# Running the last stage of a batch in pieces inside the FFN rounds of the next batch

### Which function is being tuned?

```python
xn = layernorm(x)
s = attention_16_heads(xn)            # softmax(q k / sqrt(8)) v, W_out
z = xn
for _ in range(2):                    # the two "FFN rounds"
    n = rmsnorm(z, norm_w)
    cw = combine_weights(n)           # top 2 of 4 groups, top 1 of 2 experts in each
    y = einsum("tef,edf->ted", silu(einsum("td,efd->tef", n, w1)), w2)
    z = z + einsum("ted,te->td", y, cw)
x = x + s * silu(z)

xn = layernorm(x)                     # from here on: the "last stage"
m = 5 * sigmoid(xn @ W_mag.T + b_mag); phi = phases * position * 0.01
r, i, a = cumsum(m*xn*cos(phi)), cumsum(m*xn*sin(phi)), cumsum(m)
rr, ri = rotate(r / sqrt(a), i / sqrt(a), by=phi + xn @ W_q.T + b_q)
c = layernorm(concat([xn*cos(phi), xn*sin(phi), rr, ri])) * ln_g + ln_b
s = xn + gelu(c @ W1.T + b1) @ W2.T + b2
y = einsum("etw,ewd->etd", relu(xn @ v1)**2, v2)      # 8 experts
g = silu(einsum("etd,te->td", y, top2_of_sigmoid(xn @ router_w.T)))
x = x + s * g
```

### What was edited?

The last stage of batch b is cut into pieces, `late(b, q)`, one or none for each engine at each of 32 points q; a point is one first-product chunk of an FFN round of batch b+1. After the last batch all pieces run one after the other. The first and second products of the FFN rounds now take turns in the two banks of `ps_u`, in the fixed order `x_order`; `ps_m` and `ps_y` belong to the last stage, and four banks to the score units. Experts start when their two chunks are there, `hid` becomes a ring of 6, and ScalarE weights 6 of 8 experts instead of 5. Norm, q, k, transposes and first router of the next batch are made in the attention, on `ps_y`. The filler matmuls (`keep_busy`) are gone. In the last stage the squares of the hidden values go from GpSimd and VectorE to ScalarE, ScalarE weights 6 experts instead of 4, and the mean and mean square of the context come from matmuls with one column of their own.

```diff
+        turn, x_order = {}, []
+        for loop in range(LOOPS):
+            x_order += [("zT", loop, 0), ("lg", loop, 0)] if loop else []
+            for c in range(C0):
+                x_order.append(("u", loop, c))
+                if c % 2 and c >= 3:
+                    x_order.append(("y", loop, (c - 3) // 2))
+                if loop and c == 7:
+                    x_order.append(("mpt", loop, 0))
+            x_order.append(("y", loop, E0 - 1))
+        for n, what in enumerate(x_order):
+            turn[what] = n
+        def x_of(*what):
+            return x_bank[turn[what] % 2]
+        FIRST_AT, RELU_AT = (7, 8, 9, 10, 13, 14, 17, 18), (8, 9, 10, 11, 14, 15, 18, 19)
+        SECOND_AT, WEIGHT_AT = (11, 12, 15, 16, 19, 20, 21, 22), (12, 13, 16, 17, 20, 21)
+        STATS_AT, HIDDEN_AT, GT_AT, MLP_AT = 23, (24, 25), (28, 29), 30
+        SHARE_AT, TURNS_AT, UNIT_AT = (22, 23), 10, 13
...
+                if b:
+                    store(b - 1)
+                shift(b, 1)
                 if b + 1 < B:
-                    stack(True)
-
-                e.wait_ge(w.out_ok, of.out_ok + 1)
-                e.dma_start(out[b:b + 1].rearrange("o (t p) d -> p (o t) d", p=P), outb[:, :, :]).then_inc(stored, 16)
-
+                    parts_out(b + 1)
+                    stack(b + 1)
+            store(B - 1)
...
+            def late(b, q):
+                d, more = per_batch[b], b + 1 < B
+                if q == 0:
+                    e.wait_ge(w.o_ok, d.o_ok + 4)
+                    e.wait_ge(w.on_ok, d.on_ok + 3)
+                    transposed(lambda t: o_sb[:, t * P:(t + 1) * P], into(ps_m), ident, w.oN_ps)
+                elif q == 1:
+                    e.wait_ge(w.on_ok, d.on_ok + 4)
+                    transposed(lambda t: on[:, t, :, :].rearrange("p g k -> p (g k)"), into(ps_m), ident, w.onT_ps)
+                elif q == 2:
+                    e.wait_ge(w.hT_ok, d.hT_ok + 1)
+                    if more:
+                        e.wait_ge(w.lg_ok, per_batch[b + 1].lg_ok + 1)
+                    for t in range(NT):
+                        i = e.matmul(ps_y[:, t * P:(t + 1) * P], hT[:, t * P:(t + 1) * P], wo, start=True, stop=True)
+                    i.then_inc(w.att_ps, 1)
+                elif q == 4:
+                    e.wait_ge(w.yn_ok, d.yn_ok + NT)
+                    transposed(lambda t: yn[:, t, :], into(ps_m), ident, w.ynT_ps)
+                elif q == 5:
+                    e.wait_ge(w.yT_ok, d.yT_ok + 1)
+                    for t in range(NT):
+                        i = e.matmul(ps_m[:, t * E1:(t + 1) * E1], yT[:, t * P:(t + 1) * P], wr1,
+                                     start=True, stop=True)
+                    i.then_inc(w.lg1_ps, 1)
+                    e.wait_ge(w.x1_ok, d.x1_ok + 1)
+                    e.matmul(ps_y[:, :], w_mag, yT[:, :], start=True, stop=True).then_inc(w.mq_ps, 1)
+                elif q == 6:
+                    e.wait_ge(w.sg_in, d.sg_in + 1)
+                    e.matmul(ps_m[:, :], w_q, yT[:, :], start=True, stop=True).then_inc(w.mq_ps, 1)
+                elif q in FIRST_AT:
+                    i = FIRST_AT.index(q)
+                    if i == 0:
+                        e.wait_ge(w.hi2_ok, d.hi2_ok + 1)
+                        e.wait_ge(w.tg_ok, d.tg_ok + 1)
+                    elif i == 1:
+                        e.wait_ge(w.ph_ok, d.ph_ok + 1)
+                    elif i < 4:
+                        e.wait_ge(w.r_ok, d.r_ok + i - 1)
+                    else:
+                        e.wait_ge(w.yc2_ok, d.yc2_ok + i - 3)
+                    f32r_product(ps_m[:, :] if i % 2 else ps_y[:, :], v1_hi, v1_lo, i, y_hi, y_lo,
+                                 w.lo2_ok if i == 0 else None, d.lo2_ok + 1, w.f_ps)
+                elif q in SECOND_AT:
+                    ex = SECOND_AT.index(q)
+                    e.wait_ge(w.a_ok, d.a_ok + ex + 1)
+                    if ex < 6:
+                        e.wait_ge(w.r_ok, d.r_ok + ex + 3)
+                    else:
+                        e.wait_ge(w.yc2_ok, d.yc2_ok + ex - 1)
+                    bank = ps_m if ex % 2 else ps_y
+                    for t in range(NT):
+                        i = e.matmul(bank[:, t * P:(t + 1) * P], fr[:, ex % 4, t * P:(t + 1) * P], v2_sb[:, ex, :],
+                                     start=True, stop=True)
+                    i.then_inc(w.y2_ps, 1)
+                elif q == STATS_AT:
+                    e.wait_ge(w.share_ok, d.share_ok + 1)
+                    e.wait_ge(w.c01_ok, d.c01_ok + 2)
+                    e.wait_ge(w.sq_ok, d.sq_ok + 2)
+                    for t in range(NT):
+                        for c in range(2):
+                            e.matmul(ps_y[:, 2 * t + 1:2 * t + 2], squares[:, c, t * P:(t + 1) * P], mean_col[:, :],
+                                     start=c == 0, stop=c == 1)
+                    e.wait_ge(w.ri_ok, d.ri_ok + 2)
+                    for t in range(NT):
+                        for c in range(CTX):
+                            i = e.matmul(ps_y[:, 2 * t:2 * t + 1], ctxt[:, c, t * P:(t + 1) * P], mean_col[:, :],
+                                         start=c == 0, stop=c == CTX - 1)
+                    i.then_inc(w.st_ps, 1)
+                elif q in HIDDEN_AT:
+                    half = HIDDEN_AT.index(q)
+                    if half:
+                        e.wait_ge(w.var_ok, d.var_ok + 1)
+                    else:
+                        e.wait_ge(w.share_ok, d.share_ok + 2)
+                    bank = ps_y if half else ps_m
+                    for t in range(2 * half, 2 * half + 2):
+                        for c in range(CTX):
+                            i = e.matmul(bank[:, t % 2 * G1:(t % 2 + 1) * G1], ctxt[:, c, t * P:(t + 1) * P],
+                                         w1g[:, c, :], start=c == 0, stop=c == CTX - 1)
+                    i.then_inc(w.g_ps, 1)
+                elif q in GT_AT:
+                    c = GT_AT.index(q)
+                    e.wait_ge(w.ga_ok, d.ga_ok + NT)
+                    e.wait_ge(w.ge_ok, d.ge_ok + NT)
+                    transposed(lambda t: ga[:, t, c * P:(c + 1) * P], into(ps_y if c else ps_m), ident, w.gT_ps)
+                elif q == MLP_AT:
+                    e.wait_ge(w.gT_ok, d.gT_ok + 2)
+                    for t in range(NT):
+                        for c in range(2):
+                            i = e.matmul(ps_m[:, t * P:(t + 1) * P], gT[:, c, t * P:(t + 1) * P], w2m[:, c, :],
+                                         start=c == 0, stop=c == 1)
+                    i.then_inc(w.mlp_ps, 1)
...
+                def bank_free(*what):
+                    n = turn[what]
+                    if n < 2:
+                        if b:
+                            e.wait_ge(w.o_ok, of.o_ok - 1 + n)
+                        return
+                    kind, loop, m = x_order[n - 2]
+                    if kind == "u":
+                        e.wait_ge(w.h_ok, of.h_ok + C0 * loop + m + 1)
+                    elif kind == "y" and m < ACT_EXPERTS:
+                        e.wait_ge(w.yc_ok, of.yc_ok + ACT_EXPERTS * loop + m + 1)
+                    elif kind == "y":
+                        e.wait_ge(w.z_ok, of.z_ok + NT * ((E0 - ACT_EXPERTS) * loop + m - ACT_EXPERTS + 1))
...
+                def chunk(loop, c):
+                    bank_free("u", loop, c)
+                    if c == 0:
+                        e.wait_ge(w.hi_ok, of.hi_ok + loop + 1)
+                    f32r_product(x_of("u", loop, c), w1_hi, w1_lo, c, x_hi, x_lo, w.lo_ok if c == 0 else None,
+                                 of.lo_ok + loop + 1, w.u_ps)
+                def expert(loop, ex):
+                    bank_free("y", loop, ex)
+                    e.wait_ge(w.h_ok, of.h_ok + C0 * loop + 2 * ex + 2)
+                    bank = x_of("y", loop, ex)
+                    for t in range(NT):
+                        for c in range(2):
+                            m = 2 * ex + c
+                            i = e.matmul(bank[:, t * P:(t + 1) * P], hid[:, m % RING, t * P:(t + 1) * P], w2_sb[:, m, :],
+                                         start=c == 0, stop=c == 1)
+                    i.then_inc(w.y_ps, 1)
...
+                def unit(n):
+                    if n >= 2:
+                        e.wait_ge(w.max_ok, of.max_ok + n - 1)
+                    elif n:
+                        e.wait_ge(w.v_ok, of.v_ok + 1)
+                    else:
+                        e.wait_ge(w.stack_in, of.stack_in + 16 * STACK_DMAS)
+                    j, t = n // NT, n % NT
+                    for half in range(2):
...
+                    for c in range(C0):
+                        q = C0 * loop + c
+                        chunk(loop, c)
+                        if q == 1:
+                            v_product()
+                        if c % 2 and c >= 3:
+                            expert(loop, (c - 3) // 2)
+                        if loop and c == 7:
```

(137 more changed lines are left out.)

1103 lines of the change are left out of this document (490 added, 613 removed).

### What does the profiler show before the change?

One profiled execution on the slowest core, in us unless ns is written; L12 is line 12 of the kernel. 1 busy time (PEld: TensorE's weight loads), 2 busy tenths in 40 slices (PEclk: granted clock), 3 DMA queues, 4 the chain that ended last, 5 costly groups with the idle time before them and its releaser, 6 DMA issues.

```text
span 1386.1 us, 19267 instructions
## 1 busy us (share of the span) xinstructions
PE 1196.8 (86%) x7180; PEld 794.9 (57%) x7180; DVE 931.7 (67%) x1997; ACT 747.0 (54%) x1306; POOL 398.9 (29%) x318
## 2 busy tenths in 40 slices
PE   3799869988799887998879988899879998799876
PEld 2574457634677256772667626675366754577445
DVE  7674588736787376872778629785397845887357
ACT  2446644476344854349543584536745466444763
POOL 3111271114511144210532207122171122711134
PEclk8999999999899997999989999899999999899998
DMA  4200020000200003000030000200011000200000
GB/s 174 45 3 2 0 71 16 2 3 1 71 17 2 2 1 85 3 1 3 0 85 3 3 0 23 63 2 2 1 45 41 3 2 1 70 9 2 3 1 8
DMA packets 19172, 30.11 MB, mean 22 GB/s; under 512 B 1812, under 2 KB 16533, under 8 KB 17237
## 3 DMA queue, kind: packets, MB, share of 16 engines
q1 hardware_dynamic: 19080, 28.89, 7.1%
HBM read 20.07 MB, written 8.81 MB: 21 GB/s over the span
## 4 chain that ended last, share of the span: by engine, by line
PE 52%; DVE 23%; ACT 17%; issue 3%; POOL 3%; DMA 1%; SPq 1%; POOLq 0%; DVEq 0%; ACTq 0%
ACT probs L764 11%; PE ps_y L437 11%; PE ps_m L437 8%; PE ps_s L394 6%; PE ps_u L413 4%; PE ps_u L417 3%; PE ps_u L414 3%; DVE inv L1248 2%; PE ps_u L546 2%; PE ps_m L352 2%; PE ps_u L377 2%; PE ps_u L672 1%; DVE mem L1245 1%; POOL rstd_n L837 1%; ACT part_y L710 1%
## 5 line engine op out<-in xcount | busy, mean ns | idle before, releaser
L1128 DVE TENSOR_REDUCE smax<-ps_s 128x2 f32<-128x1024 f32 x256 | 312.1, 1224 | 76.7 <-PE ps_s L394 76.3
L764 ACT ACTIVATE probs<-ps_s 128x1024 f32<-128x1024 f32 x256 | 242.2, 1024 | 23.5 <-PE ps_s L531 22.2
L869 POOL TENSOR_TENSOR z<-z,part_y 128x512 f32<-128x512 f32 x80 | 101.4, 1267 | 473.6 <-ACT part_y L710 473.6
L747 ACT ACTIVATE hid<-ps_u 128x512 f32<-128x512 f32 x176 | 105.2, 598 | 76.0 <-PE ps_u L417 67.2
L546 PE MATMUL ps_u<-probs,v_aug 128*32 128x512 f32 x1024 | 136.4, 605 | 7.1 <-ACT probs L764 7.1
L437 PE MATMUL ps_y<-w_sb,hid 128*128 128x128 f32 x1024 | 140.3, 284 | 0.0
L437 PEld LDWEIGHTS ps_y<-w_sb,hid 128*128 128x128 f32 x1024 | 122.2, 191 | 19.9 <-issue 19.9
L437 PE MATMUL ps_m<-w_sb,hid 128*128 128x128 f32 x896 | 124.7, 285 | 0.0
L531 PE MATMUL ps_s<-q_st,k_st 64*128 64x512 bf16 x512 | 94.2, 385 | 33.3 <-ACT probs L764 28.2
L437 PEld LDWEIGHTS ps_m<-w_sb,hid 128*128 128x128 f32 x896 | 107.3, 191 | 18.0 <-issue 16.3
L531 PEld LDWEIGHTS ps_s<-q_st,k_st 64*128 64x128 bf16 x512 | 22.4, 93 | 144.8 <-ACT probs L764 141.3
(11 more groups left out here) (261 smaller groups left out, 2323.3 us busy)
## 6 DMA issues: line engine op xcount, KB each, us to landing
scr_q<-parts SPq DMA_DIRECT2D x8, 384.0 KB, 2.5
scr_k<-parts SPq DMA_DIRECT2D x8, 384.0 KB, 2.5
q_st<-scr_q SPq DMA_DIRECT2D x16, 192.0 KB
k_st<-scr_k SPq DMA_DIRECT2D x16, 192.0 KB
x_next<-in_x SPq DMA_DIRECT2D x8, 256.0 KB, 3.0
q_st<-scr_q SPq DMA_DIRECT2D x16, 128.0 KB
k_st<-scr_k SPq DMA_DIRECT2D x16, 128.0 KB
out<-outb SPq DMA_DIRECT2D x8, 256.0 KB, 2.5
```

Source lines behind the costliest of these rows:

```text
L747: a(hid[:, i, :], u_bank(loop, i), ACT.Silu).then_inc(w.h_ok, 1)
L764: a(probs[:, v % 2, 2 * pair:2 * pair + 2, :], ps_s[:, 2 * pair:2 * pair + 2, :], ACT.Exp, scale=float(HD) ** -0.5).then_inc(w.p_ok, 1)
L869: link_in = e.tensor_tensor(dst[:, :, :], dst[:, :, :], part_y[:, n % 2], ALU.add)
L1128: e.tensor_reduce(smax[:, t, first:first + 3:2], ps_s[:, bank:bank + 2, :], AX.X, ALU.max).then_inc(w.max_ok, 1)
```

### How long did it take before?

| | before |
|---|---|
| time, median of three runs | 1387.56 us |
| the profiled execution: its own time, its span | 1387.9 us, 1386.1 us |
| TensorE busy, share | 1196.8 us, 86% |
| VectorE busy, share | 931.7 us, 67% |
| ScalarE busy, share | 747.0 us, 54% |
| GpSimd busy, share | 398.9 us, 29% |
| mean granted TensorE clock | 0.953 of full speed |
| chain that ended last | PE 52%, DVE 23%, ACT 17% |

### What did the forecast say?

TensorE was taken to bound the kernel: 160 us per batch against 169.5 wins 66 us over seven batches, the last stage alone costs 7 more, so 1387 - 66 + 7 = 1328 us, range 1283 to 1384.

### Faster or slower?

Run time went up by 4.5%.

| | before | after |
|---|---|---|
| time, median | 1386.74 us (4 runs) | 1446.43 us (4 runs, 1441.49 to 1452.36) |
| ratio to before, 95% interval | | 1.0446 (1.0412 to 1.0481) |
| profiled execution: own time, span | 1387.9, 1386.1 us | 1452.36, 1450.6 us |
| TensorE, VectorE, ScalarE, GpSimd busy | 1196.8, 931.7, 747.0, 398.9 us | 1217.3, 886.5, 773.5, 372.8 us |
| mean granted TensorE clock | 0.953 | 0.896 |

What follows compares the result with a forecast made beforehand.

Steps and rivals of the forecast that it cites:

- 10 us of new stalls: Merged stage, per batch: added stalls from ScalarE emptying two banks, the chain to the second norm, and q and k stack issue.
- TensorE bounds the kernel, and moved work costs what it cost: Whole kernel: TensorE limits; interleaving can gain only some 28 us of a batch, the rest is TensorE work only moved.
- about 114 us of busy time: TensorE's work in rounds with a last stage inside: 82.2 + 38.3 - 6.7, less about 3, plus 3 us.
- The one-column products add an estimated 3 us: Last stage inside the rounds: separate one-column products for the context's means add about 3 us of TensorE work.
- does not bound: Rounds with a last stage inside: VectorE under 100 us, ScalarE about 75 us, so neither bounds by sum.
- Attention takes about 36 us: Attention, with the new products put into it, takes about 36 us per batch; it was 34.0 us before.
- A batch takes 169.5 us before: Kernel before, per batch: 49.5 us of last stage, 86.0 us of FFN rounds and 34.0 us of attention.
- the forecast gain: Seven batches with interleaved last stages: 160 us each against 169.5, so 7 x 9.5 = 66 us won.
- The last batch alone costs 7 us more: End of the run: the last batch's stage, alone and in pieces over two banks, costs an estimated 7 us more.
- The way to the other side: stalls of 23 us, 1412 us: In-order queues wait for each other at 32 points: stalls 23 us per batch, about 1412 us; slower by over 1% 0.08.
- the banks and the table loads: Waits at the 32 points in the slower case: two-bank ring, and table loads between Silu and Sqrt, Sin or Gelu.
- Maxima held up behind moved pieces: Waits at the 32 points in the slower case: score units waiting for maxima behind late VectorE pieces.

### Why was the prediction wrong?

The forecast was faster, 1328 us (1283 to 1384); measured were 1446.43 us against 1386.74 us.

Why the kernel became slower, the main cause: the change splits the means of the context off into one-column matmuls, 24 in the source (48 records in the trace) for each batch instead of 12 (24 records), and puts them, in front of the hidden layer, into a stretch where TensorE has no idle time. Brought back to 12 with everything else as in the change, the kernel took 1404.15 us: 42.3 of the 59.7 us lost (by ratios to the kernel before in the same session, 4.5% became 1.65%). In the batch read, 3.4 us are the products' own stretch (6.10 against 2.70 us), and 2.5 us the matmuls behind them, which ran at a granted clock of 0.61 (7.10 us) and run at 1.00 without the added ones (4.60 us).

Which step of the forecast failed: the term "10 us of new stalls" per batch. TensorE idled for 20.4 us in the merged stage, and still for 20.0 us with the one-column products brought back to 12, so this is a loss of its own. Seven times 10.4 us are 73 of the 118 us between forecast and measurement. The one-column products, put at 3 us, were the second term at fault.

What is left at 12 one-column products lies at the two ends of the run: before the first attention (124.8 us against 120.3), and from the last attention on (104.0 us against 91.2), while the seven periods then take 167.4 us each, as before the change (167.8). So interleaving as such gained nothing, because of three more places: the wait for the stacked q and k, the change from the first FFN round to the second, and the attention.

- *TensorE bounds the kernel, and moved work costs what it cost.* The sum was right: about 114 us of busy time were forecast in the merged stage, 116.3 us measured. That TensorE bounds everywhere was not: at the change of rounds it is VectorE.
- *The one-column products add an estimated 3 us.* Their own time at full clock was right (24 records take 2.84 us at a granted clock of 1.00). That the clock would fall in them and stay down over the work behind them was not seen; with it the term is 5.9 us in the batch read. The old trace hinted at it: behind its 24 records (184.5 to 187.4 us) the granted clock was 0.53 while TensorE waited for 3 us, and 0.65 over the 5.7 us of hidden layer that followed; in six of its eight batches it fell within the records already.
- *10 us of new stalls.* The step that failed, 20.4 us. The forecast named the wait for the stacked q and k, and it was there (5.6 us); leaving the transfers out won 15.4 us. It did not see the change of rounds, where 12.9 us pass from the end of TensorE's last work for the first round (564.4 us) to the first chunk of the second (577.3 us). VectorE was busy for 13.13 of 13.70 us there with a reciprocal and a scaling of the last stage, eight shares and a rescaling that GpSimd slowed. Moving the last stage's pieces to where VectorE has room (with two GpSimd products and one step of ScalarE that go with them) gave 1418.42 us (28.0 us won, 1.4 us per batch of it in the attention); moving them just behind the change of rounds gave 1446.82 us, nothing. VectorE's total (88 us in 137) said "does not bound", and hid that it is 97% busy in the second half of the first round (546.0 to 563.6 us).
- *Attention takes about 36 us.* It took 37.1 us. From the first to the last exponential it was 32.9 us before, 35.0 us with the next batch's products in it, and 37.1 us where a last stage ran ahead of it. In both reorderings of VectorE's pieces, which also put that stage's three output operations behind the experts' shares, it was 35.8 us; that these three operations are the reason is likely, not shown. With the next batch's products cut to a quarter the kernel took 1429.17 us, and the attention 32.6 us in the first batch and 34.7 us later.
- *A batch takes 169.5 us before.* The three windows added for it overlap the next attention: from attention to attention this batch takes 167.2 us, and the mean of seven is 167.8 us. Seven times the difference is 12 us; part of the same overlap also stands in the TensorE work that the forecast carried over, so how much of the 12 us went into the forecast gain is not settled.
- *The last batch alone costs 7 us more.* It cost 18.9 us from the last attention on. Its last stage ran at a mean clock of 0.79 (0.91 before), and its one-column records took 7.9 us, against 2.8 us for the 24 before.
- *The way to the other side: stalls of 23 us, 1412 us.* The nearest to what happened, in size, but not in its parts: in the longest piece of the first round, with chunks and experts taking turns in two banks, TensorE idled for 1.3 us of 34.2 us, so the banks and the table loads cost little there. Maxima held up behind moved pieces were seen only where VectorE's pieces were put just behind the change of rounds (4.6 us between two chunks). The sum also leaves out the 7 us of the last batch: with them, stalls of 23 us give 1419 us.
- The half clock after long stops was the plain suspect, and was not the cause: with matmuls whose result nobody uses laid over the wait for q and k and over the change of rounds the clock was 1.00 there, and the kernel took 1448.98 us. The granted clock mattered here where TensorE had work and waited for no other engine: behind the one-column products, not behind the stops.

The four places (stacked q and k, change of rounds, one-column products, next batch's products in the attention) taken away or thinned out together, in a kernel that leaves work out, gave 1327.09 us, 119.3 us less and 4.1% below the kernel before; singly they gave 110.5 us. That says where the loss lies, not how much of it a kernel that does all the work could win back.

The Trainium skill, "SBUF — State Buffer", section "SBUF: two separate sides", says that VectorE and GpSimd share a pair of ports under an exclusive lock, which holds for a VectorE operation in a two-port mode or with two inputs in SBUF; the one that starts first has the ports for its whole instruction, and the other waits. The trace agrees in size: GpSimd's products take 1.26 us each, and of the four rescaling operations beside them two took 1.28 and 1.30 us, the other two 0.27 us (2.90 us in all). In the kernel before, and in both reorderings, where no such product runs beside them, each took 0.28 us (0.88 us in all). In which mode the operations ran no trace shows.

The Trainium skill, "TensorE: Matmul & The Clock Gate", section "What's actually happening", says that TensorE's clock is gated by how busy the engine has been. Read with the profile's busy column (100% from 601.5 to 614.7 us), that would have kept the clock up; it fell to half at about 606 us. The measurement decides: a busy column of 100% did not keep the clock here.

What stays open: how the 4 us before the first attention come about, and how much of the 12.8 us that the end still costs with 12 one-column products is the order of its pieces; neither was tried. Nor was the plain repair: to take the mean as one more column of the hidden product again, as before the change, and leave the rest.

### What carries over to other kernels?

Before work is moved into the shadow of another stage, list for each engine, stretch by stretch, what is busy there, not in total: an engine that is 64% busy over the stage can be full exactly where the next round waits for it. In an in-order queue moved work also moves its waits; transfers and long operations that an old serial stage hid need a new place to hide. Count matmuls with few columns as dear: they take the time of their weight loads (weight loads were busy for 6.01 of the 6.10 us), and those that follow may pay for the clock.

### What did the runs show of the hardware?

- A one-column float32 matmul record with its weights costs about 0.12 us at a granted clock of 1.00 (24 in 2.84 us). A 256-column record took 0.23 us (16 in 3.72 us).
- A run of 48 such records, 6.1 us without a gap, was followed by a granted clock of 0.5 (1.2 GHz) from about 606 us until about 613 us, though TensorE was busy without a pause. The clock was 1.00 in the 2 us ahead of the records and fell within them in all eight batches, and they took 6.1 to 8.4 us, as it fell late or early.
- Behind 24 such records in the same place it stayed at 1.0 (2.4 GHz) in four of seven periods. The number alone does not decide: in the kernel with all four places changed, the clock was 0.76 over the 7.1 us behind only 16 records, in every batch.
- Batches of one kernel with the same instructions differ by steps of about 3.2 us: with filler, periods of 174.0 and 170.8 us followed one another; in the kernel before six took 167.2 to 168.0 and one 170.6 us. With filler, 1.6 us of such a step lie in the one-column stretch (14.8 or 13.2 us).
